# A recommendation tower: low parts from a PSUM copy, high products ahead, last dense layer split

## The edit

Four things are changed. VectorE's low parts of the fields 4 to 9 are made from a copy of the high part that ScalarE writes to PSUM, alternately in `gram_ps` and `turn_ps`, for the first 8 chunks. The arena of the table buffers grows from 48 to 58 chunks, and the order of the loads changes a little. From the second couple on, TensorE does the high products of three chunks before the first low one, and VectorE makes its one-hot matrices and low parts in an order that goes with it. TensorE's warm-up products keep their number, 17, and are split by two new waits, tile 2 gets two `hop` and `pad` couples, and in tile 3 the first layer is split and the second goes through both halves together.

```diff
+FIRST_COPIED = 4
+COPY_CHUNKS = 8
+LEAD_STEPS = 3
-ARENA = 48
-PLACE = [0, 8, 16, 24, 32, 40, 0, 10, 20, 30]
-FREED_BY = [None] * 6 + [0, 1, 1, 2]
+ARENA = 58
+PLACE = [0, 8, 16, 24, 32, 40, 48, 0, 10, 20]
+FREED_BY = [None] * 7 + [0, 1, 1]
...
+        def copied(i):
+            return (gram_ps, turn_ps)[i % 2][:].rearrange("p b (k d) -> p (b k) d", d=D)[:, 0:min(CHUNKS[i], COPY_CHUNKS), :]
...
             table_dma(5)
+            table_dma(6)
             wide_dma(2)
-            table_dma(6)
+            table_dma(7)
             wide_dma(3)
-            table_dma(7)
             table_dma(8)
+            table_dma(9)
             wide_dma(4)
-            table_dma(9)
...
-                head = HEAD_STEPS if j == 0 else 1
+                head = HEAD_STEPS if j == 0 else LEAD_STEPS
                 order = [(f, name, k) for name in ("high", "low") for f in range(2) for k in range(head)]
+                if j > 0:
+                    order[:2 * head] = [(f, "high", k) for k in range(head) for f in range(2)]
...
+            def layer2_both(t):
+                for n in range(N1):
+                    pe.wait_ge(h1_saved[n // HALF], t * HALF + n % HALF + 1)
+                    for m in range(N2):
+                        mm = nc.tensor.matmul(look_ps[:, m, 0:P], w2_sb[:, n, m * P:(m + 1) * P],
+                                              h1[:, n, :], start=(n == 0), stop=(n == N1 - 1))
+                        if n == N1 - 1:
+                            mm.then_inc(h2_done, 1)
...
+            def keep_clock(count):
+                for _ in range(count):
+                    nc.tensor.matmul(look_ps[:, 2, 0:4 * SLOTS], zeros[:], zeros[:, 0:4 * SLOTS],
+                                     start=True, stop=True)
...
-            for b in range(2):
-                for q in range(0, QB, 4):
-                    nc.tensor.matmul(gram_ps[:, b, q * SLOTS:(q + 4) * SLOTS], zeros[:], zeros[:, 0:4 * SLOTS],
-                                     start=True, stop=True)
-            for _ in range(CODE_SHIFT):
-                nc.tensor.matmul(gram_ps[:, 0, 0:4 * SLOTS], zeros[:], zeros[:, 0:4 * SLOTS], start=True, stop=True)
+            keep_clock(12)
+            pe.wait_ge(wide_landed[0], 16)
+            keep_clock(3)
+            pe.wait_ge(table_landed[0], 16)
+            keep_clock(2)
...
             layer3(0)
+            hop("gram2_0")
...
             turn(2, 3)
+            pad("gram2_0")
             layer2(1, 0)
+            hop("gram2_1")
             gram(2, 0)
+            pad("gram2_1")
...
-            layer1_dense(3)
+            layer1_dense(3, 0, N1 - 1)
             turn_pairs(3, 0)
+            layer1_dense(3, N1 - 1, N1)
+            layer1_pairs(3, 0, 0, HALF)
             turn_pairs(3, 1)
-            layer1_pairs(3, 0)
+            layer1_pairs(3, 0, HALF, N1)
...
-            layer2(3, 0)
-            layer2(3, 1)
+            layer2_both(3)
...
+                dve.wait_ge(high_copied, i - FIRST_COPIED + 1)
+                n = min(CHUNKS[i], COPY_CHUNKS)
+                ins = subtract(part(low, i)[:, 0:n, :], part(table, i)[:, 0:n, :], copied(i))
+                if n < CHUNKS[i]:
+                    ins = subtract(part(low, i)[:, n:, :], part(table, i)[:, n:, :], part(high, i)[:, n:, :].bitcast(F32))
+                ins.then_inc(low_ready, 1)
...
+                make_hot(j, 0)
+                make_hot(j, 1)
                 make_low(2 * j)
-                make_hot(j, 0)
+                make_hot(j, 2)
                 make_low(2 * j + 1)
...
+            def copy_high(i):
+                act.wait_ge(high_ready, i + 1)
+                if i - 2 >= FIRST_COPIED:
+                    act.wait_ge(low_ready, i - 1)
+                if i % 2 == 1:
+                    act.wait_ge(turn_saved, 1)
+                n = min(CHUNKS[i], COPY_CHUNKS)
+                copy(copied(i), part(high, i)[:, 0:n, :].bitcast(F32)).then_inc(high_copied, 1)
```

More of the change, by code:

```diff
@@ L40 @@
 WIDE_HELD = 2
+FIRST_COPIED = 4
+COPY_CHUNKS = 8
 HEAD_STEPS = 4
-CODE_SHIFT = 9
+LEAD_STEPS = 3
 assert all(CHUNKS[2 * j] == CHUNKS[2 * j + 1] for j in range(COUPLES))
-ARENA = 48
-PLACE = [0, 8, 16, 24, 32, 40, 0, 10, 20, 30]
-FREED_BY = [None] * 6 + [0, 1, 1, 2]
-for _i in range(6, NL):
-    _last = max(f for f in range(6) if PLACE[f] < PLACE[_i] + CHUNKS[_i] and PLACE[_i] < PLACE[f] + CHUNKS[f])
+ARENA = 58
+PLACE = [0, 8, 16, 24, 32, 40, 48, 0, 10, 20]
+FREED_BY = [None] * 7 + [0, 1, 1]
+for _i in range(7, NL):
+    _last = max(f for f in range(7) if PLACE[f] < PLACE[_i] + CHUNKS[_i] and PLACE[_i] < PLACE[f] + CHUNKS[f])
     assert FREED_BY[_i] == _last // 2
@@ L144, in build @@
         h2 = sb("h2", [P, N2, P])
-        y = sb("y", [1, BATCH])
+        y = x_rows[0:1, :, :].rearrange("p t d -> p (t d)")
         turn_ps = ctx.enter_context(nc.psum_tensor("turn_ps", [P, 2, 512], F32))
@@ L161, in build @@
         high_ready = sem("high_ready")
+        high_copied = sem("high_copied")
         low_ready = sem("low_ready")
@@ L238, in _ @@
             sp.wait_ge(y_saved, TILES)
-            sp.dma_start(out.rearrange("b o -> o b"), y[:]).then_inc(out_landed, 16)
+            sp.dma_start(out.rearrange("b o -> o b"), y).then_inc(out_landed, 16)
             sp.wait_ge(out_landed, 16)
@@ L339, in gram, with layer1_dense @@
                     mm.then_inc(gram_done, 1)
-            def layer1_dense(t):
+            def layer1_dense(t, n0=0, n1=N1):
                 if t > 0:
@@ L345, in layer1_dense @@
                     pe.wait_ge(h1_saved[1], t * HALF)
-                for n in range(N1):
+                for n in range(n0, n1):
                     nc.tensor.matmul(h1_cols(n), w1_sb[:, PAIR_CHUNKS, n * P:(n + 1) * P],
@@ L359, in turn_pairs, with layer1_pairs @@
                 nc.tensor.transpose(turned_pairs(c), pairs[:, c * P:(c + 1) * P], ident[:]).then_inc(pairs_turned, 1)
-            def layer1_pairs(t, c):
+            def layer1_pairs(t, c, n0=0, n1=N1):
                 if c < 2:
@@ L484, in _, with subtract @@
             copy = nc.vector.tensor_copy
+            def subtract(out, a, b):
+                return nc.vector.tensor_tensor(out, a, b, ALU.subtract)
             def make_low(i):
-                dve.wait_ge(high_ready, i + 1)
-                nc.vector.tensor_tensor(part(low, i), part(table, i), part(high, i).bitcast(F32), ALU.subtract
-                                        ).then_inc(low_ready, 1)
+                if i < FIRST_COPIED:
+                    dve.wait_ge(high_ready, i + 1)
+                    subtract(part(low, i), part(table, i), part(high, i).bitcast(F32)).then_inc(low_ready, 1)
+                    return
+                dve.wait_ge(high_copied, i - FIRST_COPIED + 1)
[4 more added lines that the diff above has]
+                ins.then_inc(low_ready, 1)
             def make_hot(j, k):
@@ L550, in _ @@
             for j in range(1, COUPLES):
+                make_hot(j, 0)
+                make_hot(j, 1)
                 make_low(2 * j)
-                make_hot(j, 0)
+                make_hot(j, 2)
                 make_low(2 * j + 1)
-                for k in range(1, STEPS[j]):
+                for k in range(LEAD_STEPS, STEPS[j]):
                     make_hot(j, k)
@@ L617, in _ @@
             act.wait_ge(zeros_ready, 1)
-            nc.scalar.activation(y[:, 0:P], zeros[0:1, :], ACT.Relu)
+            nc.scalar.activation(h1[0:1, 0, :], zeros[0:1, :], ACT.Relu)
             make_high(0)
@@ L624, in _ @@
             make_high(4)
+            copy_high(4)
+            save_x()
             make_high(5)
-            save_x()
+            copy_high(5)
             save_look(1)
             make_high(6)
+            copy_high(6)
             make_high(7)
+            copy_high(7)
             save_look(2)
             make_high(8)
+            copy_high(8)
             make_high(9)
+            copy_high(9)
             save_look(3)
```

## The program it belongs to

```python
e = jnp.stack([tbl_0[ids[:, 0]], ..., tbl_25[ids[:, 25]]], axis=1)
combined = jnp.concatenate([e, r_dense_x[:, None, :]], axis=1)
interact = jnp.einsum('bfd,bgd->bfg', combined, combined)
z = interact[:, _TRIU_I, _TRIU_J]
h = jnp.concatenate([z, r_dense_x], axis=1)
h = jnp.maximum(h @ W_top1 + b_top1, 0.0)
h = jnp.maximum(h @ W_top2 + b_top2, 0.0)
y = h @ W_top3
```

## Where the time went without the edit

| | |
|---|---|
| median of 3 runs | 148.18 us (147.04 to 149.0) |
| the profiled execution's own time | 148.71 us |
| its span | 146.9 us |
| PE (TensorE matmul) busy | 100.2 us, 68% |
| PEld (TensorE weight load) busy | 83.8 us, 57% |
| DVE (VectorE) busy | 56.9 us, 39% |
| ACT (ScalarE) busy | 34.4 us, 23% |
| POOL (GpSimd) busy | 69.1 us, 47% |
| instruction fetches, queue q8 | 12 packets, 0.20 MB |

### Its profile

One profiled execution on the slowest core, in us unless ns is written; L12 is line 12 of the kernel. 1 busy time (PEld: TensorE's weight loads), 2 busy tenths in 40 slices (PEclk: granted clock), 3 DMA queues, 4 the chain that ended last, 5 costly groups with the idle time before them and its releaser, 6 DMA issues.

```text
span 146.9 us, 3397 instructions
## 1 busy us (share of the span) xinstructions
PE 100.2 (68%) x1522; PEld 83.8 (57%) x1522; DVE 56.9 (39%) x113; ACT 34.4 (23%) x59; POOL 69.1 (47%) x72
## 2 busy tenths in 40 slices
PE   7939999999999981211100100189899996897894
PEld 7928888786878851010000000079897995795792
DVE  0289999999999201000000000006116213320620
ACT  4053481535232212000000000011123330334111
POOL 4787878788788777777777774000000000000000
PEclk9999999999999999655555555557999999999999
DMA  4899976888942222121122112000000000000000
GB/s 83 292 404 367 373 249 187 288 265 279 342 138 55 57 58 51 54 54 45 48 54 54 54 54 54 0 4 0 0 4 4 4 4 4 4 0 4 4 0 3
DMA packets 6001, 14.68 MB, mean 100 GB/s; under 512 B 1889, under 2 KB 2913, under 8 KB 5858
## 3 DMA queue, kind: packets, MB, share of 16 engines
q1 hardware_dynamic: 3938, 10.26, 20.6%
q0 software_dynamic: 2048, 4.20, 10.4%
HBM read 14.45 MB, written 0.00 MB: 98 GB/s over the span
## 4 chain that ended last, share of the span: by engine, by line
PE 38%; issue 27%; DVE 24%; DMA 5%; ACT 3%; SPq 1%
DVE onehot L498 14%; PE gram_ps L336 11%; DVE low L488 8%; PE look_ps L367 8%; PE look_ps L297 6%; PE look_ps L377 5%; DMA table<-tbl_dram 5%; PE turn_ps L320 5%; ACT vecs L593 2%; PE look_ps L347 2%; DVE dots L506 2%; DVE pairs L520 1%; PE look_ps L359 1%; ACT high L573 1%; PE look_ps L386 1%
## 5 line engine op out<-in xcount | busy, mean ns | idle before, releaser
L254 POOL DMA_INDIRECT rows<-tbl_dram,ids_rows x64 | 68.2, 1066 | 20.3 <-issue 19.2
L336 PE MATMUL gram_ps<-vecs 128*27 128x27 f32 x1024 | 16.0, 201 | 38.1 <-issue 37.4
L336 PEld LDWEIGHTS gram_ps<-vecs 128*27 128x27 f32 x1024 | 12.9, 115 | 41.7 <-issue 40.1
L297 PE MATMUL look_ps<-onehot,high 128*128 128x512 f32 x88 | 33.8, 402 | 3.2 <-DVE onehot L498 2.2
L297 PE MATMUL look_ps<-onehot,low 128*128 128x512 f32 x88 | 32.9, 392 | 0.1
L498 DVE TENSOR_SCALAR onehot<-ids_wide,row_ids 128x1024 fp32r<-128x1024 int32 x44 | 30.0, 744 | 5.5 <-DMA ids_wide<-ids_look_dram 5.5
L506 DVE STREAM_TRANSPOSE dots<-gram_ps 128x352 f32<-128x352 f32 (+2 forms) x12 | 5.6, 466 | 56.2 <-PE gram_ps L336 56.2
L593 ACT COPY vecs<-turn_ps 128x512 f32<-128x512 f32 x16 | 9.4, 596 | 55.4 <-PE turn_ps L320 53.1
L297 PEld LDWEIGHTS look_ps<-onehot,high 128*128 128x128 f32 x88 | 16.3, 188 | 8.2 <-DVE onehot L498 3.2
L297 PEld LDWEIGHTS look_ps<-onehot,low 128*128 128x128 f32 x88 | 16.5, 188 | 3.8 <-DVE low L488 0.5
L573 ACT CAST high<-table 128x1024 fp32r<-128x1024 f32 (+1 forms) x10 | 11.3, 1138 | 15.2 <-DMA table<-tbl_dram 10.7
(11 more groups left out here) (32 smaller groups left out, 41.6 us busy)
## 6 DMA issues: line engine op xcount, KB each, us to landing
table<-tbl_dram SPq DMA_DIRECT2D x6, 512.0 KB
ids_wide<-ids_look_dram SPq DMA_DIRECT2D x5, 512.0 KB
table<-tbl_dram SPq DMA_DIRECT2D x4, 640.0 KB
rows<-tbl_dram,ids_rows POOLq DMA_INDIRECT x64
w_sb<-w_dram SPq DMA_DIRECT2D x1, 1024.0 KB
w_sb<-w_dram SPq DMA_DIRECT2D x1, 512.0 KB
x_rows<-x_dram SPq DMA_DIRECT2D x1, 256.0 KB
ids_rows<-ids_gather_dram SPq DMA_DIRECT2D x1, 32.0 KB, 1.8
```

The source lines that it names most:

```text
L254: nc.gpsimd.indirect_dma_start(rows[:, t * NG + i, :], None, tables[GATHER_FIELDS[i]], bass.IndirectOffsetOnAxis(ap=ids_rows[:, t * NG + i ...
L297: mm = nc.tensor.matmul(look_ps[:, j % 2 * 2 + f, :], weights, onehot[:, (STEP0[j] + k) % RING, f * BATCH:(f + 1) * BATCH], start=(name == ...
L336: mm = nc.tensor.matmul(gram_ps[32 * j:32 * j + SLOTS, b, q * SLOTS:(q + 1) * SLOTS], v, v, start=True, stop=True)
```

## A guess before measuring

The prediction took 96.27 us as fixed by the gathers, with only the 50.6 us tail after it counting. From 148.2 it took 1.2, 0.7 and 0.3 to reach 146.0, and put the likeliest at 145.8 us, range 139 to 149.

## Measured

The edit cost 10.4% of the run time.

The change makes the kernel slower: 164.0 us against 148.83 us, medians of 10 runs each; the ratio is 1.1037, with a 95% interval of 1.0979 to 1.1094. Two of the ten executions after the change took over 170 us, and the ratio leaves them out. The profiled execution has a span of 161.4 us against 146.9.

The account below looks back on a forecast made before the run.

Parts of the forecast that it names:

- The look-ups do not set the end: Table look-ups, bound by VectorE: 1 to 3 us shorter, all falling into the wait before 96.27, so worth nothing.
- The end of the wait is fixed by the gathers: Tile 0's first gram product: TensorE waits 37.4 us for its next instructions, until 96.27 us, a time the gathers fix.
- The tail: The 50.6 us from 96.27 to the end, where savings of 1.2, 0.7 and 0.3 us were expected.
- The jumps for tile 2: In the tail, new jumps can remove the 1.19 us wait for issue at 121.98.
- The split of tile 3's first layer: In the tail, splitting it gives TensorE work during VectorE's last transposes and packing, saving an estimated 0.7 us.
- Layer 2 by both halves: In the tail, doing layer 2 by both halves may save an estimated 0.3 us of its 2.11.
- The way to slower: Twice as many products after the last gather, at 0.7 us each, adding about 4 us, to 152 us; slower 0.10.
- The other branch: Moved code frees TensorE's held-up instructions; tile 3 waits only for its last rows, about 108 us in all; 15 in 100.
- the held stretch: TensorE's instructions in tile 0's first gram product, held up until the gathers are over; 75 products run at 96.27.

## Afterwards

### Why the prediction was wrong

The forecast was 145.8 us, within 139 to 149, with a chance of 0.10 for slower. Measured were 164.0.

**The main cause.** VectorE reads the high part from a copy in PSUM, and TensorE does three high products ahead. Together they make TensorE's counts of finished look-up steps late at a place where the late counts cost time. A step is one chunk of both fields of a couple, and TensorE raises a semaphore by one when it has done it; VectorE may refill a slot of its ring of seven one-hot matrices only when the step that used it is counted. While GpSimd issued one gather every 1.25 us, the count of the 24th step was acted on 44 us after its last product (the product starts at 48.89, the copy that waits for it at 93.64). So TensorE got no more matrices, and 15 of the 44 steps were left for the time after the gathers. Each part without the other is harmless within 1%: with three products ahead and the copies made, but the high part read from SBUF, the kernel took 148.75 us beside 147.97, and with the copies read and one product ahead 148.63 beside 147.38. The two parts together, put into the kernel before, took 164.2.

**The link to the gathers.** With the gathers of tile 0 alone, 16 in place of 64, no count was late after 26 us. With GpSimd made to pause behind every second gather, and the copies still read from PSUM, the changed kernel took 138.49 us, and no count was late in the look-ups. So the late counts hang on gathers that follow each other without a rest. How VectorE's operand comes in is in part argued. Subtractions of two SBUF operands stretched the gathers that they met, and those with a PSUM operand didn't; that this stretch gives the counts the room to catch up was not tried by itself. The Trainium skill, "SBUF — State Buffer", section "Who interferes with whom", says that a VectorE instruction with two SBUF inputs contends with a GpSimd instruction that reads SBUF, and one with at most one SBUF input, outside VectorE's two-port modes, doesn't; for the subtractions the traces agree, with 1.53 and 1.49 us against 1.02 and 0.94.

**The look-ups do not set the end: wrong, and this is the step that failed.** The prediction took the look-ups as 1 to 3 us shorter, with all of that lost in the wait behind them, and put them at nothing in its sum. There were some 42 us between their end (54.6) and the end of the wait (96.3), and I took that as room. They grew by 56 us, to 110.7, and went through it: the second half of tile 0's gram products started at 113.57 in place of 98.47, 15.1 us later, and the whole span is 14.5 us longer. Nor did the copy make anything faster: 1,210 ns from PSUM against 1,214 from SBUF for 128x1024, and the fields of 10 chunks need a second subtraction of 418 ns, together 1,628 against 1,478 ns.

**The end of the wait is fixed by the gathers: half right.** Before the change TensorE waits 37.4 us for "issue" between the gram products of tile 0, until 96.27 us, and the prediction took that time as set by the gathers alone. With the gathers of tile 0 alone, this wait shrank to 0.4 us and the kernel took 109.9 us, so the wait does hang on the gathers. But the prediction read "issue" as an instruction stream that is held up, and no run bears that out. After the change TensorE's products start as soon as their matrices are there, and it is their counts that are late. I looked at that wait as a fixed piece of the gram products. I now take it as a state that can begin anywhere in the gathers, and that the change let begin in the look-ups. That the same backlog stops TensorE in the gram products of the kernel before is argued from this and from the two runs in which its waits of 2.6 us are gone (16 gathers; pauses between the gathers), not shown by itself.

**The tail: right in its sign, too large.** Expected were 2.2 us less behind the first half of tile 0's gram products; from the second half on it is 0.6 us less. The jumps for tile 2 were to remove 1.19 us of issue: that wait is gone from its place, but 0.30, 0.45 and 0.17 us stand elsewhere in the chain. The split of tile 3's first layer was to save 0.7 us: from VectorE's first transposition of that tile to layer 2 it takes 4.89 us in place of 4.92, so it is worth nothing. Layer 2 by both halves was to save 0.3: it went from 2.11 to 1.84 us, but the last layer then took 0.61 in place of 0.39.

**The way to slower.** The prediction named it as more products that come at their slow pace after the last gather, for 4 us. What came was late counts in the look-ups, for 15.1 us; that the two are one phenomenon is argued, as said. The other branch that it named, some 108 us if the code's new place frees the held stretch, did not come. The 109.9 us with 16 gathers are no test of it, as 48 gathers are left out there.

**Open.** Why steps are counted every 1.4 to 2.1 us with one product ahead, but for most of the time from 34 us on every 8 to 13 us with three, isn't settled. With three ahead TensorE does 9 products of a couple, and needs three new matrices, before the product that counts the first step, so a ring of 7 has less to give; TensorE then idles, and its granted clock is at the lower of its two levels, 0.5, in most of that time (38 to 93 us). Which of the two matters was not tried. What inside the chip delays the counts isn't shown either.

### What to carry to other kernels

A long idle stretch is not free room for what lies ahead of it, when the thing that makes it can spread: ask what starts the wait, and whether the change touches that. With GpSimd gathers in flight, look at when an engine's count is acted on by others, not only at when its instruction ends. Moving an operand of VectorE to PSUM can make GpSimd's instructions shorter, here from 1.5 to 1.0 us; that is not always a gain, and it should be timed by itself.

### What the runs showed of the hardware

- TensorE's semaphore counts can arrive 44 us after the product that makes them (product at 48.89, the waiting copy at 93.64) while GpSimd issues one gather every 1.25 us. They came together some 7 us after the last gather was issued. With pauses in GpSimd's stream no count was late in the look-ups, and in the gram stage one came 2.7 us late.
- A VectorE subtraction with both operands in SBUF went with gather instructions of 1.53 and 1.49 us; with one operand in PSUM they took 1.02 and 0.94 us, and the subtraction is no faster itself (1,210 against 1,214 ns). A gather that meets no VectorE instruction takes 0.94 us; one that meets one-hot comparisons mostly takes 1.0 to 1.2, and in single cases 1.5.
- Slowing the gathers down on purpose, by 64 memsets with 25.6 us of GpSimd's time, made this kernel 25 us faster than the change and 10 us faster than the kernel before (138.49 against 148.35 us).
